# One query operand per unit for the row maxima and for the scores of an attention kernel

**Profile.** The page is one execution under the profiler, slowest core; times in us unless marked ns, Lnnn a source line. Parts: engine busy times, 40 slices in busy tenths (PEclk is TensorE's granted clock), DMA queues, the critical chain, the costliest instruction groups (busy, mean ns, idle before and its releaser), DMA issues. The chain is left out here.

```text
span 1924.8 us, 31645 instructions
## 1 busy us (share of the span) xinstructions
PE 1793.8 (93%) x13000; PEld 830.1 (43%) x13000; DVE 1157.7 (60%) x1566; ACT 1130.8 (59%) x2092; POOL 82.1 (4%) x158
## 2 busy tenths in 40 slices
PE   6999999999998999677999999999999999689999
PEld 3544434444334444332333333333333333457676
DVE  7556686777614100469788988988898860611111
ACT  3436566667774322230788878878887887233433
POOL 3011101000000000020000000000000000000000
PEclk9558898888888999775899999999999999789999
DMA  2100000000000000100000000000000000010000
GB/s 98 61 1 2 1 1 1 1 1 1 1 1 1 1 0 0 51 1 0 1 1 1 2 1 1 1 2 1 1 2 1 1 1 1 1 34 11 22 22 22
DMA packets 16766, 17.12 MB, mean 9 GB/s; under 512 B 2994, under 2 KB 13695, under 8 KB 16127
## 3 DMA queue, kind: packets, MB, share of 16 engines
q1 hardware_dynamic: 16639, 15.32, 2.5%
HBM read 14.26 MB, written 1.05 MB: 8 GB/s over the span
## 5 line engine op out<-in xcount | busy, mean ns | idle before, releaser
L556 DVE TENSOR_REDUCE maxp<-banks 128x2 f32<-128x1024 f32 (+3 forms) x800 | 942.7, 1200 | 253.2 <-PE banks L423 145.0
L536 ACT ACTIVATE probs<-banks 128x512 f32<-128x512 f32 (+3 forms) x1664 | 855.7, 571 | 274.8 <-PE banks L442 255.8
L455 PE MATMUL banks<-probs,V 128*9 128x256 f32 (+3 forms) x6272 | 516.0, 403 | 6.9 <-POOL probs L508 6.2
L442 PE MATMUL banks<-Qx,K 64*128 64x512 f32 (+3 forms) x1664 | 460.6, 512 | 6.6 <-ACT probs L536 6.3
L423 PE MATMUL banks<-K,Qm 64*128 64x512 f32 (+3 forms) x1664 | 389.5, 452 | 30.7 <-DVE maxp L556 30.0
L442 PEld LDWEIGHTS banks<-Qx,K 64*128 64x128 f32 x1664 | 188.9, 197 | 390.8 <-ACT probs L536 316.6
L423 PEld LDWEIGHTS banks<-K,Qm 64*128 64x128 f32 x1664 | 187.6, 211 | 83.3 <-DVE maxp L556 67.6
L455 PEld LDWEIGHTS banks<-probs,V 128*9 128x9 f32 x6272 | 93.7, 89 | 261.7 <-ACT probs L536 192.3
L945 DVE SCALAR_TENSOR_TENSOR x<-banks,wts,x 128x128 f32<-128x128 f32 x128 | 36.0, 344 | 195.9 <-PE banks L908 195.9
L933 ACT ACTIVATE work<-banks,eb 128x512 f32<-128x512 f32 x128 | 86.4, 688 | 104.3 <-PE banks L899 101.9
L908 PEld LDWEIGHTS banks<-work 128*128 128x128 f32 x1024 | 118.1, 192 | 11.5 <-issue 11.5
(11 more groups left out here) (126 smaller groups left out, 921.6 us busy)
## 6 DMA issues: line engine op xcount, KB each, us to landing
tables<-in_tables SPq DMA_DIRECT2D x2, 2048.0 KB, 9.6
work<-in_ew SPq DMA_DIRECT2D x16, 256.0 KB, 2.9
flex<-in_h SPq DMA_DIRECT2D x2, 1024.0 KB, 7.8
x<-in_x SPq DMA_DIRECT2D x4, 256.0 KB, 4.1
out<-x SPq DMA_DIRECT2D x4, 256.0 KB, 2.3
cst<-in_consts SPq DMA_DIRECT2D x1, 864.5 KB, 5.8
flex<-in_w SPq DMA_DIRECT2D x3, 256.0 KB, 3.0
flex<-in_w_qk SPq DMA_DIRECT2D x1, 256.0 KB, 5.9
```

The lines of the kernel that those rows point to most:

```text
L442: mm = pe.matmul(ebank(e)[:, first:CW], k.K[rows, 2 * g + b, kt * P:(kt + 1) * P], k.Qx[rows, n % 2, b, first:CW], start=True, stop=True)
L455: mm = pe.matmul(acc[32 * j:32 * j + HD + 1, low:high], k.V9[:, kt, g * HG + j, :], k.probs[:, slot + j, low:high], start=(kt == 0), stop= ...
L536: act.activation(k.probs[:, HG * (s % 2) + j, first:CW], ebank(e)[:, first:CW], ACT.Exp, scale=scale).then_inc(e_done, 1)
L556: dve.tensor_reduce(dst, src, AX.X, ALU.max).then_inc(m_done, 1)
```

**Old kernel.**

- median of 3 runs: 1938.62 us
- profiled execution: 1926.7 us
- its span: 1924.8 us
- TensorE busy: 1793.8 us (93%)
- VectorE busy: 1157.7 us (60%)
- ScalarE busy: 1130.8 us (59%)
- maxima on VectorE, L556: 942.7 us in 800
- exponentials on ScalarE, L536: 855.7 us in 1664
- building of all query operands on TensorE, L393: 69.0 us in 128

**Computes.**

```python
x = x + _L0_attn_ref(_layernorm(x), ...)   # causal: softmax(q k^T / sqrt(8)) v, 16 heads of 8
x = x + _L0_ffn_ref(_layernorm(x), ...)
x = x + _L1_attn_ref(_layernorm(x), ...)   # all keys: softmax(q k^T / 12) v, 16 heads of 8
x = x + _L1_ffn_ref(_layernorm(x), ...)    # 8 experts, the 2 best of each token
```

**Change tried.**

`Qm` and `Qx` become one buffer `Q` with three slots. The queries of a unit are selected and copied once, two units ahead. When the maxima are known, four transposing matmuls put the negated maxima of all four heads into a single bank, and ScalarE copies rows 32 to 63 and 96 to 127 of it into the slot in place, each copy read twice by broadcasting, for both pairs of heads. The operand rows 32 to 35 (and 96 to 99) now hold a high and a low part for each of the two pairs, and the rows of ones in `K` pick the two that belong to its pair; before the shift rows are written these query rows are zero. Buffer indices and waits follow a new list of jobs for the three banks.

```diff
-                dve.tensor_scalar(built(r, 0), k.banks[:, 4 * (r % 2):4 * (r % 2) + 2, :], k.ones_col[:, 0:1], None, ALU.add
+                dve.tensor_scalar(built(r, 0), k.banks[:, 4 * (r % 2):4 * (r % 2) + 2, :], k.ones_col[:, rounds[r][1]:rounds[r][1] + 1], None, ALU.add
...
-                               bias=k.ones_col[:, 0:1]).then_inc(k_built_act, 1)
+                               bias=k.ones_col[:, rounds[r][1]:rounds[r][1] + 1]).then_inc(k_built_act, 1)
...
-    e_base = [6]
-    for n in range(NU):
-        e_base.append(e_base[n] + HG * steps[n] + 2 * (n + 2 < NU) + 2 * (n + 1 < NU))
-    qx_after = [steps[n] - 2 for n in range(NU)]
-
-    def qm_job(n, b):
-        return 2 * n + b if n < 2 else e_base[n - 2] + HG + b
-
-    def qx_job(n, b):
-        return 4 + b if n == 0 else e_base[n - 1] + HG * (qx_after[n - 1] + 1) + 2 * (n + 1 < NU) + b
-
-    def exp_job(n, kt, j):
-        return e_base[n] + HG * kt + j + 2 * (kt > 0 and n + 2 < NU) + 2 * (kt > qx_after[n] and n + 1 < NU)
+    shift_after = [steps[n] - 2 for n in range(NU)]
+
+    def exp_bank_jobs():
+        for n in (0, 1):
+            yield from (("queries", n, b) for b in (0, 1))
+        yield ("shift", 0)
+        for n in range(NU):
+            for kt in range(steps[n]):
+                yield from (("scores", n, kt, j) for j in range(HG))
+                if kt == 0 and n + 2 < NU:
+                    yield from (("queries", n + 2, b) for b in (0, 1))
+                if kt == shift_after[n] and n + 1 < NU:
+                    yield ("shift", n + 1)
+
+    e_number = {job: number for number, job in enumerate(exp_bank_jobs())}
+    exp_job = lambda n, kt, j: e_number["scores", n, kt, j]
...
-            def plain_queries(n, b, e):
+            def build_queries(n):
                 c, g = units[n]
                 rows = slice(32 * g, 32 * g + 32)
+                for b in (0, 1):
+                    e = e_number["queries", n, b]
+                    wait_bank(e)
+                    pe.matmul(ebank(e), k.sel[rows, SEL_QHI, b, :], k.qb[rows, 0, c * CW:(c + 1) * CW],
+                              start=True, stop=False)
+                    pe.matmul(ebank(e), k.sel[rows, SEL_QLO, b, :], k.qb[rows, 1, c * CW:(c + 1) * CW],
+                              start=False, stop=True).then_inc(e_ready, 1)
+
+            def turn_shift(n):
+                e = e_number["shift", n]
                 wait_bank(e)
-                pe.matmul(ebank(e), k.sel[rows, SEL_QHI, b, :], k.qb[rows, 0, c * CW:(c + 1) * CW], start=True, stop=False)
-                return pe.matmul(ebank(e), k.sel[rows, SEL_QLO, b, :], k.qb[rows, 1, c * CW:(c + 1) * CW],
-                                 start=False, stop=True)
-
-            def build_qm(n):
-                for b in (0, 1):
-                    plain_queries(n, b, qm_job(n, b)).then_inc(e_ready, 1)
-
-            def build_qx(n):
                 pe.wait_ge(shift_ready, n + 1)
-                for b in (0, 1):
-                    e = qx_job(n, b)
-                    plain_queries(n, b, e)
-                    for t in range(TC):
-                        mm = pe.matmul(ebank(e)[:, t * P:(t + 1) * P], k.shiftM[:, b, t, :], k.identr[:, :],
-                                       start=False, stop=True, skip_group_check=True)
-                    mm.then_inc(e_ready, 1)
+                for t in range(TC):
+                    mm = pe.matmul(ebank(e)[:, t * P:(t + 1) * P], k.shiftM[:, t, :], k.identr[:, :], start=True, stop=True)
+                mm.then_inc(e_ready, 1)
 
             def score_maxima(n, i):
                 c, g = units[n]
                 t, blocks, a, w, diagonal = reductions(n)[i]
                 m = m_base[n] + i
                 if i == 0:
-                    pe.wait_ge(e_done, qm_job(n, 1) + 1)
+                    pe.wait_ge(e_done, e_number["queries", n, 1] + 1)
                 if m >= 2:
                     pe.wait_ge(m_done, m - 1)
                 for q, b in enumerate(blocks):
                     for half in (0, 1):
                         rows = slice(HALF * half, HALF * half + HALF)
                         out = mpair(m)[:, half, q * w:(q + 1) * w]
-                        mm = pe.matmul(out, k.Qm[rows, n % 2, b, t * P:(t + 1) * P],
+                        mm = pe.matmul(out, k.Q[rows, n % 3, b, t * P:(t + 1) * P],
...
-                if kt == 0 and j in (0, 2):
-                    pe.wait_ge(e_done, qx_job(n, b) + 1)
+                if kt == 0 and j == 0:
+                    pe.wait_ge(e_done, e_number["shift", n] + 1)
                 mm = pe.matmul(ebank(e)[:, first:CW], k.K[rows, 2 * g + b, kt * P:(kt + 1) * P],
-                               k.Qx[rows, n % 2, b, first:CW], start=True, stop=True)
+                               k.Q[rows, n % 3, b, first:CW], start=True, stop=True)
                 mm.then_inc(e_ready, 1)
 
...
-                            build_qm(n + 2)
-                        if b == 1 and kt == qx_after[n] and n + 1 < NU:
-                            build_qx(n + 1)
+                            build_queries(n + 2)
+                        if b == 1 and kt == shift_after[n] and n + 1 < NU:
+                            turn_shift(n + 1)
...
-            build_qm(0)
-            build_qm(1)
+            build_queries(0)
+            build_queries(1)
             for item in first_reductions(0) + last_reductions(0) + first_reductions(1):
                 score_maxima(*item)
-            build_qx(0)
+            turn_shift(0)
...
-            def take_queries(dst, e):
+            def take_queries(n):
+                for b in (0, 1):
+                    e = e_number["queries", n, b]
+                    act.wait_ge(e_ready, e + 1)
+                    act.activation(k.Q[:, n % 3, b, :], ebank(e), ACT.Copy).then_inc(e_done, 1)
+
+            def take_shift(n):
+                e = e_number["shift", n]
                 act.wait_ge(e_ready, e + 1)
-                act.activation(dst, ebank(e), ACT.Copy).then_inc(e_done, 1)
-
-            def take_qm(n):
-                for b in (0, 1):
-                    take_queries(k.Qm[:, n % 2, b, :], qm_job(n, b))
-
-            def take_qx(n):
-                for b in (0, 1):
-                    take_queries(k.Qx[:, n % 2, b, :], qx_job(n, b))
-
-            take_qm(0)
-            take_qm(1)
-            take_qx(0)
+                for half in (0, 1):
+                    rows = slice(HALF * half + SHIFT_ROW, HALF * half + HALF)
+                    copy = act.activation(k.Q[rows, n % 3, :, :],
+                                          ebank(e)[rows, :].unsqueeze(1).to_broadcast([HALF - SHIFT_ROW, 2, CW]), ACT.Copy)
+                copy.then_inc(e_done, 1)
+
+            take_queries(0)
+            take_queries(1)
+            take_shift(0)
...
-                        take_qm(n + 2)
-                    if kt == qx_after[n] and n + 1 < NU:
-                        take_qx(n + 1)
+                        take_queries(n + 2)
+                    if kt == shift_after[n] and n + 1 < NU:
+                        take_shift(n + 1)
 
         @block.vector
         def _(dve):
...
-            rows_of = lambda part: k.shiftM[:, :, :, :].rearrange("p b t (i s) -> p t b i s", i=2)[:, :, :, :, SHIFT_ROW + part]
+            def rows_of(part):
+                rows = k.shiftM[:, :, :].rearrange("p t (i s) -> p t i s", i=2)[:, :, :, SHIFT_ROW:SHIFT_ROW + 4]
+                return rows.rearrange("p t i (b r) -> p t b i r", b=2)[:, :, :, :, part]
+
             by_block = lambda n: k.negm[:, n % 2, :, :].rearrange("p t (b i) -> p t b i", b=2)
 
             def shift_high(n):
                 dve.wait_ge(neg_ready, n + 1)
                 if n:
-                    dve.wait_ge(e_ready, qx_job(n - 1, 1) + 1)
+                    dve.wait_ge(e_ready, e_number["shift", n - 1] + 1)
...
-        k.Qm, k.Qx = sb("Qm", [P, 2, 2, CW], F32R), sb("Qx", [P, 2, 2, CW], F32R)
+        k.Q = sb("Q", [P, 3, 2, CW], F32R)
-        k.shiftM = sb("shiftM", [P, 2, TC, P], F32R)
+        k.shiftM = sb("shiftM", [P, TC, P], F32R)
-        k.ident64, k.ones_col = sb("ident64", [P, HALF], BF16), sb("ones_col", [P, 1])
+        k.ident64, k.ones_col = sb("ident64", [P, HALF], BF16), sb("ones_col", [P, 2])
...
-    ones = np.isin(p % HALF, (SHIFT_ROW, SHIFT_ROW + 1)).astype(np.float32)
+    ones = np.stack([np.isin(p % HALF - SHIFT_ROW, (2 * parity, 2 * parity + 1)) for parity in (0, 1)], 1).astype(np.float32)
-                           (p[:, None] % HALF == np.arange(HALF)).astype(np.float32), ones[:, None]], 1).astype(np.float32)
+                           (p[:, None] % HALF == np.arange(HALF)).astype(np.float32), ones], 1).astype(np.float32)
```

More of the change, by code:

```diff
@@ L40 @@
 SEL_QHI, SEL_QLO, SEL_KHI, SEL_KLO = range(4)
-CST_SEL, CST_MASK_MAX, CST_MASK_EXP, CST_IDENT64, CST_ONES, CST_END = 128, 1152, 1408, 1664, 1728, 1729
+CST_SEL, CST_MASK_MAX, CST_MASK_EXP, CST_IDENT64, CST_ONES, CST_END = 128, 1152, 1408, 1664, 1728, 1730
 class Core:
@@ L75, in _ @@
```

(4 more changed lines are left out.)

**Outcome.** Faster: a run takes 2.7% less time than it did.

The changed kernel takes 1882.14 us (median of 4 runs, 1875.59 to 1888.39), the kernel before 1934.45 us in the same comparison: a ratio of 0.9733, with a 95% interval of 0.9672 to 0.9795. The profiled execution of after lies at the slow end of its runs (1888.39 us) and that of before near the fast end of its own (1926.7 us, with runs up to 1941.95), so the two traces show 38.3 us of the difference, and some 14 us of the medians' 52 us are in no trace.

What follows compares the result with a forecast made beforehand. VectorE's maxima were taken to set layer 1's pace, broken by each query rebuild, with ScalarE's copies next in line. About 10 us in layer 1 and 15 in layer 0, together some 24 us, gave 1914 us, range 1888 to 1934.

Steps and rivals of the forecast that it cites:

- the direction: Whole kernel: faster by over 1% with chance 0.57, within 1% 0.36, slower by over 1% 0.07.
- What bounds the kernel there: Layer 1 attention: VectorE's maxima set the pace, broken once per unit by the query rebuild; ScalarE's copies are next in line.
- The gain per build in layer 1: Layer 1 builds: copies of about 1.15 us, exponentials resume 0.7 us earlier, about 15 x 0.7 = 10 us.
- One build taken for all: Layer 1: 0.7 of one build's 2.83 us of VectorE idleness counted as saved, times about 15.
- The gain in layer 0: Layer 0: TensorE is the slower side, ScalarE waiting 31.0 us in 28 copies; about 1 us per unit, 15 us.
- The sum: Both layers' attention: about 10 us in layer 1 and 15 us in layer 0, together some 24 us.
- The case with a time close to the measured one: Fast side: were ScalarE able to catch up, 2 us in 31 units would give 1877 us; no chance of its own.

Runs made afterwards that it cites:

- half the copies: Changed kernel with the shift rows written for the first pair of heads only, each copy 32 rows by 512 instead of 1,024; 1819.69 us, 0.9398 of before.
- four matmuls on 128 rows: Old-work-put-back kernel, its four 512-column matmuls per unit contracting over 128 rows (identity times a block of K) instead of 32; 1902.31 us, 0.9839 of before.
- eight matmuls on 128 rows: The kernel with four 512-column matmuls per unit on 128 rows, with eight instead of four; 1932.15 us, 0.9993 of before.

**Why the prediction was wrong: the direction held, the size did not.**

**The main cause of the gain.** TensorE no longer builds the queries a second time when the maxima are known. With that work put back and all else left as changed, the kernel took 1955.6 us against 1882.1 us: it was worth 73 us, 64 of which the traces of the two show. Some 46 us are an estimate of its plain time, 1.5 us (44.6 against 43.1 us for a unit of layer 1) in each of 31 builds, during which ScalarE and VectorE stand. With the rest goes a lower clock of TensorE: 0.78 against 0.81 in layer 0, and a stretch at half clock in three units of layer 1 against none. Against the gain stands ScalarE's new way of copying: with the old work put back the kernel is 23 us slower than the kernel before (1955.6 against 1932.6 us). What differs between those two is mainly the copying: two copies of 1,024 elements that start when all of TensorE's work is done, for two of 512 of which the first ran while TensorE built the second bank. Their clocks differ too (0.78 against 0.82 in layer 0), so the 23 us are not the price of longer copies alone.

**What bounds the kernel there: right.** VectorE's maxima set the pace of layer 1 (1.22 us each, back to back, before and after), and the rhythm broke where the queries were rebuilt. TensorE did run two scores ahead and then stand at the bank being copied: in one build of layer 1 its next weight load waited 0.88 us for the copy, its matmuls 0.37 us. ScalarE did become the limit: with copies half as wide the exponentials stopped for 1.24 us instead of 2.09, and the kernel took 1819.7 us.

**The gain per build in layer 1: mis-sized.** 0.7 us was forecast, from copies of 1.15 us. They took 1.016 us, so the pause of the exponentials shrank by 0.95 us (3.04 to 2.09), and a unit by 0.9 us (44.0 to 43.1). A copy of 512 elements took 597 ns on 128 partitions (before) and 589 ns on 32 (half the copies), and one of 1,024 on 32 partitions 1016 ns: 0.82 to 0.83 ns per element more, and the partitions hardly count. The Trainium skill, page "ScalarE: Activation LUTs", section "Step-by-step: what each stage is for", puts it at 0.833 ns per element regardless of function; the traces agree.

**One build taken for all: the step that failed.** The forecast rested on a single build, one with 2.83 us of idleness on VectorE, and multiplied what it would save there. That build was one at full clock. Of 14 builds in layer 1, those between the first and the last, seven were followed by some 3 to 7 us at half clock, with units of 45.5 to 46.95 us instead of 44.0 us: together 14.8 us. After the change none was. So of the 26.9 us that 13 of these units gave, more than half is clock, a term that the prediction did not have at all. Without the 14.8 us the 38.3 us between the two traces would be 23.5 us, close to the 24 us forecast; but that is in part luck, as the plain gain in layer 1 was larger than forecast and that of layer 0 smaller.

All six kernels, by the length of a unit of layer 1 at full clock, the units with a fall of the clock among these 14, and the length and mean granted clock of 15 units of layer 0 (the rows below after are the changed kernel with one edit):

| kernel | unit at full clock, us | with a fall | layer 0, us | clock in layer 0 |
|---|---|---|---|---|
| before | 44.0 | 7 of 14 | 483.0 | 0.82 |
| after | 43.1 | none | 473.0 | 0.81 |
| old matmuls back, 32 rows | 44.6 | 3 of 14 | 505.6 | 0.78 |
| four matmuls on 128 rows | 44.1 | none | 464.8 | 0.90 |
| eight matmuls on 128 rows | 45.0 | 1 of 14 | 480.7 | 0.90 |
| half the copies | 42.2 | none | 429.8 | 0.90 |

**The gain in layer 0: too large.** About 15 us was forecast, because ScalarE waited 31.0 us for TensorE in 28 copies there, against 12.3 us in 24 in layer 1; 10.0 us came. That reading was wrong: 12.48 of the 31.0 us are one wait at the start of the stage, which the change does not touch (11.33 us after), and the other copies waited 0.69 us each against 0.51. The wait of the copies between units went, but then the wider copies made TensorE wait (0.75 us in one build, with the clock halved right behind it), and over layer 0 the clock stayed where it was, 0.82 before and 0.81 after. With the copies halved it was 0.90, and the 15 units took 43.2 us less than after, an estimated 13 us of which is the copy itself. But a wait of 0.67 us at the same bank, with four matmuls on 128 rows put in, left the clock at 1.00, so the wait alone is not shown to be the cause.

**The sum.** 10 and 15 us were forecast and added up to some 24 us, where they make 25; the two traces show 38.3 us and the medians 52 us. 1914 us was too slow, and the range, from 1888 us up, began 6 us above the median. The case with a time close to the measured one (1877 us, if ScalarE caught up 2 us per build) came out by another way: ScalarE caught up nothing beyond the 0.95 us. Some 14 us of the medians' difference lie between executions that were not traced. They too go with the clock, as the recorded mean clocks of single executions suggest: the kernel before had 0.893 in one of 1923.04 us and 0.882 in one of 1940.88 us, the changed one 0.905 in one of 1875.59 us and 0.894 in one of 1888.39 us. Why the clock fell in some builds and not in others of the same instructions is open.

**What to carry to other kernels.**

Work that is rebuilt on a feeding engine, in front of two engines that starve, is worth removing even if the next engine pays a part of it: here the work was worth 73 us, and all but 23 us of that were kept. Before pricing a recurring detour from the timeline, list all its repetitions with their periods and the granted clock: the one that was read may be a plain one among costlier ones. And take a wait at the start of a stage out of a sum of waits before calling it a wait per unit. When the copy that ends a detour becomes the limit, its length in the free dimension (elements per partition) is what counts, not how few partitions it has: 1016 ns for 1,024 elements on 32 partitions, 597 ns for 512 on 128.

**What the runs showed of the hardware that was not expected.**

In the kernel before, the granted clock fell to half while TensorE was, by the profile, busy for 2.00 of 2.00 us (the ends of matmuls are modelled there), in a stretch of 512-column matmuls on 32 rows and shift matmuls whose weight loads waited 0.37 us. In the changed kernel with such matmuls put back, the clock of layer 0 was 0.78. With the 512-column matmuls on 128 rows in their place it was 0.90, and 1.00 in layer 1; with twice as many it was the same, with one fall in 14 units. So more work in the array went with a higher clock (0.81 without it), and with a layer 0 that is 8.2 us shorter than without that work (464.8 against 473.0 us). Whether it is the rows or the gaps that count, no run shows. The Trainium skill, page "TensorE: Matmul & The Clock Gate", section "What's actually happening", says that the low clock is the default and that activity lifts it, and gives idleness as what brings it back; the two levels agree with the windows here, but in that stretch the clock fell without TensorE being idle by the profile, so here the measurement decides.

The weight load that followed the matmuls on 32 rows waited 0.37 us, and the one that followed matmuls on 128 rows did not. The Trainium skill, page "TensorEngine Tiling (Array Packing)", section "Key Properties", says that a change of the tiling mode drains TensorE; the traces agree, and here the exponentials resumed 0.54 us later per build with the matmuls on 32 rows (3.58 against 3.04 us).
